# The last four attention steps written out, with the first feed-forward unit's pre-activations between them

## The chip, the cores and the metric

The kernel runs on one core of one Trainium2 chip. The metric is the device time of one execution in microseconds (us). The kernel before took 754.02 us, the median of 3 runs between 752.81 and 755.58.

## The reference

One decoder layer over `x` of shape (8, 128, 512): eight batches of 128 tokens with 512 features. Three blocks follow each other, each with a residual and a layer norm.

```
x = layernorm(x + self_attention(x))          # small, over the batch axis, returns x + message
x = layernorm(x + cross_attention(x, ctx))    # 32 query heads, 8 key/value heads of 128
x = layernorm(x + mixture(x))                 # 3 experts, the best 2 of each batch

cross_attention:  q = rmsnorm(x Wq);  k = rmsnorm(ctx Wk);  v = ctx Wv
                  scores = q k / sqrt(128) + mask;  p = softmax(scores);  out = (p v) Wo
mixture:          pre[e] = h w1[e] + b1[e];  act = tanh, gelu, silu for e = 0, 1, 2
                  expert[e] = act w2[e] + b2[e];  gates = softmax(h, ratio of two means of |h|)
                  sum of the two best experts, weighed by their gates
```

Four query heads share one key/value head, which makes eight groups of heads.

## The kernel before

Matrices are multiplied as sums of two halves: a tensor `t` is split into `t_hi` (a rounded copy) and `t_lo = t - t_hi`, and a product takes three matmuls (hi by hi, hi by lo, lo by hi). `_hi` is written by ScalarE (a copy) or by GpSimd, `_lo` by a subtraction on VectorE or GpSimd.

The cross attention runs in 64 steps, step `t = 8 g + b` for head group `g` and batch `b`; `LAST` is 63 and `NT` is 64. A step goes through all engines: TensorE multiplies the query projection three or four steps ahead (`queries`), and ScalarE, VectorE and GpSimd normalise it. It goes through DRAM and back to change its layout (`q_out`, `q_in` in SyncE's queue). TensorE makes the scores (`scores`); VectorE adds the mask and takes the row maximum; ScalarE takes exponentials (`exps`); VectorE the reciprocals (`row_recip`); ScalarE multiplies (`normalise`); VectorE reorders the probabilities into `p_b` (`block_probs`). They too go through DRAM and back (`p_out`, `p_in`) into `pt`, which ScalarE and VectorE split (`save_p`, `p_rest`: `pt_hi`, `pt_lo`). TensorE multiplies with the values (`attend`), ScalarE and VectorE split the result (`save_attention`, `attention_rest`: `at_hi`, `at_lo`), TensorE projects it (`project_out`), and VectorE adds it to `x1` (`add_o`). The scores tile `sx`, the split tiles and the bank of each product exist once, so a step's parts wait for those of the step before.

A batch has its whole cross attention after its step in group 7 (steps 56 to 63). Then VectorE takes statistics (`stats_when_added`), GpSimd the reciprocal root (`ln_rsqrt`), VectorE applies both (`ln_apply`), TensorE turns the result (`turn_x2`), and ScalarE and VectorE split it into `x2_hi` and `x2_lo` (`save_x2`, `x2_rest`).

The mixture runs in six units: half of the batches (four) by one expert. A unit has four pre-activations (`before_activation`, 12 matmuls each), four activations on ScalarE (`activate`, which also writes `hid_hi`), four subtractions (`hid_rest`), and 48 output matmuls (`output`). Unit 0 needs `x2` of batches 0 to 3 alone. The router's sums (`gates`, `row_sum`, `turn_gates`) stand around unit 0. The experts' weights are loaded by SyncE's queue (`load_ff`, 24 pieces of 256 KB through four slots) and split by GpSimd (`split_ff`).

Nothing is scheduled by a planner: each engine has one queue, and its order is the order of the calls written under `@block.sync`, `@block.gpsimd`, `@block.scalar`, `@block.vector` and `@block.tensor`. An engine waits at the head of its queue on semaphores, so what stands behind a waiting instruction waits too. Before the change the 64 steps are one loop on each engine, with `if i >= NT - 3` and the like for the turns and norms of the last steps, and the rest is written out behind it.

Of the kernel before, what the change touches and what calls it, by code (L numbers as in the profile page):

```python
# [169 lines left out]
def build(nc, x_nat, x_cols, x_rows, ctx_t, mask, wq_t, wkv_t, wo_t, qn_w, kn_w,  # L170
          gate_c, gate_last, gate_bias, w1, b1_t, w2, b2, out, q_dram, p_dram):
    with ExitStack() as stack:
# [133 lines left out]
        cur[0] = at["wv_hi"]  # L306
        y_raw = sb("y_raw", [P, 4, D])
        b2_b = sb("b2_b", [P, E, D])
        gt = sb("gt", [P, 43, B])
# [3 lines left out]
        assert cur[0] <= at["wv_lo"]  # L313
        cur[0] = at["v_all"]
        x2_hi = sb("x2_hi", [P, KT, T], F32R)
        x2_lo = sb("x2_lo", [P, KT, T], F32R)
        cur[0] = at["q_n"]
        hid_hi = sb("hid_hi", [P, KT, HALF_T], F32R)
        cur[0] = at["v_hi"]
        hid_lo = sb("hid_lo", [P, KT, HALF_T], F32R)  # L320
        cur[0] = at["sx"]
        hid = sb("hid", [P, 2, HALF_T])
        cur[0] = at["pt"]
        gates_t = sb("gates_t", [P, T])
# [1268 lines left out]
```

## Time and profile before

| | before |
|---|---|
| median of 3 runs | 754.02 us |
| profiled execution | 754.19 us |
| its span | 752.5 us |
| mean granted TensorE clock | 0.990 |
| TensorE busy | 719.1 us (96%) |
| VectorE busy | 519.8 us (69%) |
| ScalarE busy | 427.4 us (57%) |
| GpSimd busy | 357.0 us (47%) |

The span is the time from the first to the last instruction; the execution's own time is 1.7 us longer. A share is an average over stages: TensorE is busy throughout except in short stretches, and what such a stretch costs is read from its own rows. The granted clock is the share of TensorE's full speed that the chip allowed.

### The profile page before, as it was taken

To read this page: it belongs to the slowest core of one execution; us is meant where nothing else is said; L and a number is where in the kernel's file an instruction comes from. 1 tells how busy PE (TensorE), PEld (TensorE's weight loads), DVE (VectorE), ACT (ScalarE), POOL (GpSimd) and SP (SyncE) were. 2 spreads that over 40 slices of the span, in tenths; PEclk is the share of its full clock that TensorE was granted. 3 is DMA by queue.
4 is the path that set the end of the run, shared out by engine and by line. 5 is a ranking of instruction groups with operands and counts; after the bars stand their busy time and mean duration, and the time that the engine had idled before them with its cause. 6 is when DMAs were issued, how large, how long until landed. Compare 5 with 4: busy or idle time off the path is not lost.

```text
span 752.5 us, 12145 instructions
## 1 busy us (share of the span) xinstructions
PE 719.1 (96%) x3518; PEld 601.8 (80%) x3518; DVE 519.8 (69%) x970; ACT 427.4 (57%) x1692; POOL 357.0 (47%) x331
## 2 busy tenths in 40 slices
PE   6999999989999999999999999999997699999996
PEld 4788778878888888888888888888885487888885
DVE  6776623577778777877878778778786764483536
ACT  4465333557767767767767777776774453323220
POOL 5443431575565564564564564474255559600101
PEclk9999999999999999999999999999998899999999
DMA  8743001356566565565566566555553413200101
GB/s 268 236 141 98 29 28 57 114 169 199 168 196 204 171 197 186 181 190 191 175 203 197 176 190 198 185 186 168 180 182 117 160 49 109 60 1 1 57 0 56
DMA packets 115761, 106.74 MB, mean 142 GB/s; under 512 B 13424, under 2 KB 81520, under 8 KB 115696
## 3 DMA queue, kind: packets, MB, share of 16 engines
q1 hardware_dynamic: 115696, 105.97, 44.7%
q8 instruction: 28, 0.46, 0.3%
q14 instruction: 37, 0.30, 0.1%
HBM read 70.27 MB, written 35.65 MB: 141 GB/s over the span
## 4 chain that ended last, share of the span: by engine, by line
PE 84%; DVE 7%; DMA 2%; ACT 2%; issue 2%; SPq 1%; POOL 1%; POOLq 0%; DVEq 0%
PE bank L1264 14%; PE bank L1500 7%; PE bank L1435 7%; PE bank L1398 7%; PE bank L1436 7%; PE bank L1400 7%; PE bank L1399 7%; PE bank L1437 7%; PE bank L1413 7%; PE bank L1274 3%; PE bank L1276 3%; PE bank L1275 3%; PE bank L1307 1%; DMA p_dram<-p_b 1%; PE bank L1298 1%
## 5 line engine op out<-in xcount | busy, mean ns | idle before, releaser
L530 POOL TENSOR_TENSOR q_rstd<-q_ms,neghalf 128x4 f32<-128x4 f32 x64 | 64.5, 1008 | 182.0 <-DVE q_ms L1036 181.2
L787 ACT ACTIVATE sx<-sx,neg_max 128x128 f32<-128x128 f32 x256 | 99.8, 391 | 85.0 <-DVE neg_max L1074 85.0
L1435 PE MATMUL bank<-wo_hi,at_hi 128*128 128x512 f32 x256 | 106.8, 417 | 11.3 <-DVE at_lo L901 11.1
L1436 PE MATMUL bank<-wo_lo,at_hi 128*128 128x512 f32 x256 | 101.5, 396 | 0.0
L1437 PE MATMUL bank<-wo_hi,at_lo 128*128 128x512 f32 x256 | 101.1, 395 | 0.0
L795 ACT ACTIVATE sx<-sx,rsum 128x128 f32<-128x128 f32 x256 | 81.2, 390 | 3.3 <-DVE rsum L1078 3.3
L780 ACT ACTIVATE junk<-bank 128x128 f32<-128x128 f32 x256 | 66.5, 273 | 16.1 <-PE bank L1400 15.8
L901 DVE TENSOR_TENSOR pt_lo<-pt,pt_hi 128x512 fp32r<-128x512 f32 x64 | 51.3, 802 | 34.4 <-ACT pt_hi L693 33.9
L1413 PEld LDWEIGHTS bank<-k_t,q_t 128*128 128x128 f32 x512 | 67.4, 192 | 4.8
L1398 PE MATMUL bank<-wq_hi_a,x_hi 128*128 128x512 f32 x176 | 68.8, 391 | 1.5 <-DVE x_lo L901 1.5
L530 POOL TENSOR_TENSOR rstd<-ve,neghalf 128x1 f32<-128x1 f32 (+1 forms) x18 | 11.7, 652 | 122.5 <-DVE ve L1012 116.8
L1045 DVE TENSOR_TENSOR q_n<-bank,q_rstd 128x512 f32<-128x512 f32 x64 | 44.3, 692 | 36.6 <-POOL q_rstd L530 36.6
L1400 PE MATMUL bank<-wq_hi_a,x_lo 128*128 128x512 f32 x176 | 68.5, 389 | 0.0
L1399 PE MATMUL bank<-wq_lo_a,x_hi 128*128 128x512 f32 x176 | 68.5, 389 | 0.0
L1413 PE MATMUL bank<-k_t,q_t 128*128 128x128 f32 x512 | 67.8, 276 | 0.0
L1435 PEld LDWEIGHTS bank<-wo_hi,at_hi 128*128 128x128 f32 x256 | 49.1, 192 | 20.7 <-DVE at_lo L901 12.4
L693 ACT ACTIVATE pt_hi<-pt 128x512 fp32r<-128x512 f32 x64 | 40.2, 627 | 38.9 <-DMA pt<-p_dram 38.7
L1084 DVE STREAM_TRANSPOSE p_b<-sx 128x512 f32<-128x512 f32 x64 | 45.5, 711 | 21.5 <-ACT sx L795 21.0
L856 ACT ACTIVATE hid<-bank,b_sb 128x512 f32<-128x512 f32 x24 | 16.5, 689 | 72.9 <-PE bank L1264 69.6
L1437 PEld LDWEIGHTS bank<-wo_hi,at_lo 128*128 128x128 f32 x256 | 49.0, 191 | 10.6
L1436 PEld LDWEIGHTS bank<-wo_lo,at_hi 128*128 128x128 f32 x256 | 49.2, 192 | 8.1
L780 ACT ACTIVATION_READ_ACCUMULATOR junk<-bank 128x1 f32 x256 | 52.5, 205 | 0.0
(178 smaller groups left out, 1891.1 us busy)
## 6 DMA issues: line engine op xcount, KB each, us to landing
q_dram<-q_b SPq DMA_DIRECT2D x64, 256.0 KB, 2.2
q_t<-q_dram SPq DMA_DIRECT2D x256, 64.0 KB, 2.1
p_dram<-p_b SPq DMA_DIRECT2D x64, 256.0 KB, 2.3
pt<-p_dram SPq DMA_DIRECT2D x256, 64.0 KB, 2.0
raw<-wq_t SPq DMA_DIRECT2D x32, 256.0 KB, 3.1
raw<-wo_t SPq DMA_DIRECT2D x32, 256.0 KB, 2.9
raw<-w SPq DMA_DIRECT2D x24, 256.0 KB, 2.7
cols<-x_cols SPq DMA_DIRECT2D x8, 256.0 KB, 3.1
```

The source lines that it names most:

```text
L530: return pool.tensor_tensor(dst, src, neghalf[:, 0:n], ALU.pow)
L780: ins = act.activation(junk[:, bass.ts(h, P)], pb[Q_BANKS[t % 2]][:, bass.ts(h, P)], ACT.Square, accum_out=q_ss[:, t % 2, h:h + 1])
L787: ins = act.activation(sx[:, h, :], sx[:, h, :], ACT.Exp, bias=neg_max[:, h:h + 1], accum_out=esum[:, h:h + 1])
L795: ins = act.activation(sx[:, h, :], sx[:, h, :], ACT.Copy, scale=rsum[:, h:h + 1])
L1264: ins = pe.matmul(out_ap, w, m, start=(i == 0), stop=(i == n - 1))
L1398: pe.matmul(bank_, x_hi[:, k, tok], hi, start=(k == 0), stop=False)
L1399: pe.matmul(bank_, x_hi[:, k, tok], lo, start=False, stop=False)
L1400: ins = pe.matmul(bank_, x_lo[:, k, tok], hi, start=False, stop=(k == KT - 1))
L1413: ins = pe.matmul(pb[0][:, bass.ts(i, P)], q_t[:, t % 2, i, :], k_t[:, g, bass.ts(b, P)], start=True, stop=True)
L1435: pe.matmul(pb[4][:], at_hi[:, h, :], hi, start=(h == 0), stop=False)
L1436: pe.matmul(pb[4][:], at_hi[:, h, :], lo, start=False, stop=False)
L1437: ins = pe.matmul(pb[4][:], at_lo[:, h, :], hi, start=False, stop=(h == R - 1))
```

## The change

Three things change.

- **The loop of attention steps ends at step 59**, and steps 60 to 63 are written out on every engine. On TensorE the four pre-activations of unit 0 now stand between the attends and projections of steps 61 to 63, where they stood behind the attends of steps 62 and 63. The turns of `x2` for batches 0 to 3 stand around the projection of step 59 and the attend of step 60, `gates(0)` ahead of the last projection, and the turn of batch 7 and `gates(1)` between the outputs of unit 0. VectorE, ScalarE and GpSimd get matching orders. Pre-activations of unit 0 get four banks in place of two, and tiles move in memory so that they don't lie over those of the attention.
- **The weight loads are spread.** Four pieces were issued at step 58, two at 61, two at 62, and the rest after the steps. Now one is issued at step 52, one at 53, two at each of steps 59 to 63, and the rest after them. The split of the last values on GpSimd moves from step 60 to 59.
- **Unit 1**: two of its activations and subtractions stand ahead of the gate exponentials' part, two behind.

The core of the diff (tile moves, and lines that only rename, are left out):

```diff
-        GATE_BANKS = (3, 6)
+        GATE_BANKS = (0, 6)
...
-        X2_BANKS = (7, 7, 2, 7, 2, 7, 2, 6)
+        X2_BANKS = (7, 2, 3, 5, 2, 2, 2, 6)
...
+        PRE_BANKS = [(1, 3, 5, 7)] + [(0, 1, 0, 1)] * (2 * E - 1)
...
@@ SyncE
-                if i == NT - 6:
+                if i == NT - 12:
                     sp.wait_ge(s.wq_lo_done, 4 * G)
+                    load_ff(0, 1)
+                if i == NT - 11:
+                    load_ff(1, 2)
+                if i == NT - 5:
                     sp.wait_ge(s.wo_lo_done, 4 * G)
-                    load_ff(0, 4)
-                if i == NT - 3:
-                    load_ff(4, 6)
-                if i == NT - 2:
-                    load_ff(6, 8)
+                    load_ff(2, 4)
+                if i >= NT - 4:
+                    n = 4 + 2 * (i - NT + 4)
+                    load_ff(n, n + 2)
             sp.wait_ge(s.s_done, NT)
-            load_ff(8, 24)
...
+            load_ff(12, 24)
@@ GpSimd
-            for i in range(NT):
+            for i in range(NT - 4):
...
-                if j == 4:
+                if j == (3 if last else 4):
...
-                if last and j >= 3:
-                    if j == 4:
-                        pool.wait_ge(s.q_done, NT)
-                        split_ff(0, 1)
-                    if j >= 5:
-                        split_ff(2 * j - 9, 2 * j - 7)
-                    ln_rsqrt(3 + j - 3, j - 3)
...
+            ln_rsqrt(3, 0)
+            queries_rsqrt(LAST)
+            pool.wait_ge(s.q_done, NT)
+            split_ff(0, 4)
+            ln_rsqrt(4, 1)
+            ln_rsqrt(5, 2)
+            ln_rsqrt(6, 3)
+            split_ff(4, 6)
+            ln_rsqrt(7, 4)
+            split_ff(6, 8)
             ln_rsqrt(8, 5)
@@ ScalarE, behind the loop
+            exps(LAST - 2)
+            act.wait_ge(s.v_lo_done, 2 * G)
+            save_x2(0)
+            normalise(LAST - 2)
+            save_p(LAST - 3)
+            save_x2(1)
+            save_attention(LAST - 3)
+            save_x2(2)
+            save_x2(3)
+            exps(LAST - 1)
+            normalise(LAST - 1)
             activate(0, 0)
+            save_p(LAST - 2)
+            save_attention(LAST - 2)
+            exps(LAST)
+            normalise(LAST)
+            activate(0, 1)
+            save_x2(4)
+            save_p(LAST - 1)
+            save_attention(LAST - 1)
+            activate(0, 2)
+            row_sum(0)
+            row_sum(1)
+            save_x2(5)
+            activate(0, 3)
             save_p(LAST)
...
@@ VectorE, behind the loop (score_head(t): masked add and row maximum)
+            score_head(LAST - 2)
+            ln_apply(3, 0)
+            add_o(LAST - 5)
+            attention_rest(LAST - 4)
...
+            score_head(LAST - 1)
+            add_o(LAST - 3)
+            stats_when_added(4)
+            row_recip(LAST - 1)
+            block_probs(LAST - 1)
+            hid_rest(0, 0)
+            p_rest(LAST - 2)
+            attention_rest(LAST - 2)
+            score_head(LAST)
             ln_apply(7, 4)
             add_o(LAST - 2)
+            stats_when_added(5)
+            row_recip(LAST)
+            block_probs(LAST)
+            hid_rest(0, 1)
+            x2_rest(4)
             p_rest(LAST - 1)
...
@@ TensorE, behind the loop
+            scores(LAST - 3)
+            project_out(LAST - 6)
+            attend(LAST - 5)
+            scores(LAST - 2)
+            project_out(LAST - 5)
+            attend(LAST - 4)
+            turn_x2(0)
+            project_out(LAST - 4)
+            scores(LAST - 1)
+            turn_x2(1)
+            attend(LAST - 3)
+            turn_x2(2)
+            turn_x2(3)
+            project_out(LAST - 3)
+            scores(LAST)
+            before_activation(0, 0)
+            attend(LAST - 2)
+            before_activation(0, 1)
             project_out(LAST - 2)
-            turn_x2(3)
+            turn_x2(4)
             attend(LAST - 1)
-            before_activation(0, 0)
+            before_activation(0, 2)
             project_out(LAST - 1)
-            turn_x2(4)
+            turn_x2(5)
+            before_activation(0, 3)
             attend(LAST)
-            before_activation(0, 1)
+            turn_x2(6)
+            gates(0)
             project_out(LAST)
-            turn_x2(5)
-            before_activation(0, 2)
-            turn_x2(6)
-            before_activation(0, 3)
-            turn_x2(7)
-            gates(0)
-            gates(1)
-            pe.wait_ge(s.gates_saved, 1)
-            pe.wait_ge(s.o_added, NT)
+            pe.wait_ge(s.act_done, KT)
...
+                        if unit == 0 and m == 1:
+                            turn_x2(7)
+                        if unit == 0 and m == 2:
+                            gates(1)
+                        if unit == 0 and m == 3:
```

Three places of the queues follow. Line numbers differ between the two kernels, since the written-out lists add lines; `x_76` is `x1`, the residual, and `x_lo` is `x2_lo` here.

VectorE between the masked add of step 61 (`sx`, not shown) and that of step 62. Before, in the loop, from the reciprocal of step 61 on:

```order
L1078 RECIPROCAL rsum<-esum 128x4
L1094 TENSOR_TENSOR x_76<-x_76,bank 128x512
L1017 TENSOR_SCALAR x_76<-x_76,mv,rstd 128x512
L901 TENSOR_TENSOR at_lo<-bank,at_hi 128x512
L1084 STREAM_TRANSPOSE p_b<-sx 128x4x4x32
L901 TENSOR_TENSOR pt_lo<-pt,pt_hi 128x512
L1010 BN_STATS bn<-x_76 128x6
L1011 BN_AGGR mv<-bn 128x2
L1012 TENSOR_SCALAR ve<-mv 128x1
L901 TENSOR_TENSOR x_lo<-bank,x_hi 128x4x128
L1069 TENSOR_TENSOR sx<-bank,mask_sb 128x512
```

After, from the second application of a norm on (ahead of it stand the reciprocal of step 61, an addition, `at_lo` and two sets of statistics):

```order
L1040 TENSOR_SCALAR x_76<-x_76,mv,rstd 128x512
L1117 TENSOR_TENSOR x_76<-x_76,bank 128x512
L924 TENSOR_TENSOR pt_lo<-pt,pt_hi 128x512
L1033 BN_STATS bn<-x_76 128x6
L1034 BN_AGGR mv<-bn 128x2
L1035 TENSOR_SCALAR ve<-mv 128x1
L1107 STREAM_TRANSPOSE p_b<-sx 128x4x4x32
L924 TENSOR_TENSOR x_lo<-bank,x_hi 128x4x128
L1040 TENSOR_SCALAR x_76<-x_76,mv,rstd 128x512
L924 TENSOR_TENSOR x_lo<-bank,x_hi 128x4x128
L1040 TENSOR_SCALAR x_76<-x_76,mv,rstd 128x512
L924 TENSOR_TENSOR at_lo<-bank,at_hi 128x512
```

Step 61's `p_b` stood ahead of step 60's `pt_lo` and stands behind it now; four subtractions for `x2_lo` and two more norms stand ahead of step 62's masked add, where one of each stood.

GpSimd from the root for the queries of step 63 on. Before:

```order
L530 TENSOR_TENSOR q_rstd<-q_ms,neghalf 128x4
L537 TENSOR_TENSOR v_hi<-v_all,ones 128x512
L539 TENSOR_TENSOR v_lo<-v_all,v_hi 128x512
L537 TENSOR_TENSOR w_hi_136<-raw,ones 128x512
L539 TENSOR_TENSOR w_lo_137<-raw,w_hi_136 128x512
L530 TENSOR_TENSOR rstd<-ve,neghalf 128x1
```

After:

```order
L532 TENSOR_TENSOR q_rstd<-q_ms,neghalf 128x4
L539 TENSOR_TENSOR w_hi_136<-raw,ones 128x512
L541 TENSOR_TENSOR w_lo_137<-raw,w_hi_136 128x512
L539 TENSOR_TENSOR w_hi_136<-raw,ones 128x512
L541 TENSOR_TENSOR w_lo_137<-raw,w_hi_136 128x512
L539 TENSOR_TENSOR w_hi_136<-raw,ones 128x512
L541 TENSOR_TENSOR w_lo_137<-raw,w_hi_136 128x512
L539 TENSOR_TENSOR w_hi_136<-raw,ones 128x512
L541 TENSOR_TENSOR w_lo_137<-raw,w_hi_136 128x512
L532 TENSOR_TENSOR rstd<-ve,neghalf 128x1 x3
```

Four splits of weights stand ahead of the root for batch 1, where one stood, and the values' split is gone from there.

ScalarE from the exponentials of step 62 to the normalisation of step 63. Before:

```order
L787 ACTIVATE sx,esum<-sx,neg_max 128x128 x4
L693 ACTIVATE at_hi<-bank 128x512
L795 ACTIVATE sx<-sx,rsum 128x128 x4
L693 ACTIVATE pt_hi<-pt 128x512
L693 ACTIVATE x_hi<-bank 128x4x128
L813 ACTIVATE junk,row_abs<-x_76 128x512
L787 ACTIVATE sx,esum<-sx,neg_max 128x128 x4
L693 ACTIVATE at_hi<-bank 128x512
L795 ACTIVATE sx<-sx,rsum 128x128 x4
```

After:

```order
L791 ACTIVATE sx,esum<-sx,neg_max 128x128 x4
L799 ACTIVATE sx<-sx,rsum 128x128 x4
L851 ACTIVATE hid_151<-bank,b_sb 128x512
L697 ACTIVATE hid_hi<-hid_151 128x512
L697 ACTIVATE pt_hi<-pt 128x512
L697 ACTIVATE at_hi<-bank 128x512
L791 ACTIVATE sx,esum<-sx,neg_max 128x128 x4
L799 ACTIVATE sx<-sx,rsum 128x128 x4
```

The activation of unit 0 and its copy (`hid`, `hid_hi`) stand ahead of step 61's `pt_hi` now.

## Rows read from the trace of the kernel before

**Rows 1.** Windows: length; busy us of PE, PEld, DVE, ACT, POOL; clock; DMA.

```profile
549.60:600.03 50.43, 38.11 (x167) 30.85 (x165) 37.24 (x70) 28.07 (x103) 29.15 (x28) 0.86 0.47 147
600.03:636.96 36.93, 35.61 (x171) 27.79 (x172) 22.30 (x39) 14.55 (x30) 27.01 (x25) 1.00 0.28 90
636.96:752.50 115.54, 109.52 (x483) 90.05 (x481) 63.26 (x124) 32.30 (x47) 19.27 (x19) 1.00 0.09 32
```

**Rows 2.** The chain of waits: start, duration, what it was.

```profile
560.83 5.34 DMA p_dram<-p_b
...
566.19 0.33 SPq L437
...
569.46 0.64 ACT pt_hi L693
...
570.81 0.61 DVE bn L1010
...
571.75 0.70 DVE sx L1069
...
637.12 10.88 PE bank L1264 x48
```

**Rows 3.** SyncE's queue in order of time: start, issuing time, transfers.

```profile
557.01 1.83 SPq L421 DMA_DIRECT2D q_t<-q_dram  x4
558.93 1.80 SPq L444 DMA_DIRECT2D raw<-w  x4
```

**Rows 4.** DMA issues of the whole page: size and median us to landing.

```profile
p_dram<-p_b SPq DMA_DIRECT2D x64, 256.0 KB, 2.3
...
raw<-w SPq DMA_DIRECT2D x24, 256.0 KB, 2.7
```

**Rows 5.** GpSimd in order of time: two weight splits begin.

```profile
572.42 1.04 POOL L537 TENSOR_TENSOR w_hi<-raw,ones 128x512 fp32r<-128x512 f32 x1
...
574.77 1.04 POOL L537 TENSOR_TENSOR w_hi<-raw,ones 128x512 fp32r<-128x512 f32 x1
```

**Rows 6.** VectorE in order of time; the idle time before an instruction in brackets.

```profile
563.24 0.71 DVE L1052 STREAM_TRANSPOSE q_b<-q_n 128x512 f32<-128x512 f32 x1
...
579.41 0.68 DVE L1069 TENSOR_TENSOR sx<-bank,mask_sb 128x512 f32<-128x512 f32 x1
...
583.20 0.54 DVE L1017 TENSOR_SCALAR x<-x,mv,rstd 128x512 f32<-128x512 f32 x1
...
584.88 1.52 DVE L901 TENSOR_TENSOR pt_lo<-pt,pt_hi 128x512 fp32r<-128x512 f32 x1
...
591.72 1.15 DVE L1017 TENSOR_SCALAR x<-x,mv,rstd 128x512 f32<-128x512 f32 x1
```

**Rows 7.** ScalarE in order of time.

```profile
564.12 1.26 ACT L795 ACTIVATE sx<-sx,rsum 128x128 f32<-128x128 f32 x4
...
582.88 1.27 ACT L795 ACTIVATE sx<-sx,rsum 128x128 f32<-128x128 f32 x4
...
603.85 0.69 ACT L856 ACTIVATE hid<-bank,b_sb 128x512 f32<-128x512 f32 x1 [2.21 <-PE bank L1264]
...
605.11 0.62 ACT L693 ACTIVATE pt_hi<-pt 128x512 fp32r<-128x512 f32 x1
```

**Rows 8.** TensorE in order of time: projections, attends, a turn, unit 1.

```profile
584.40 0.50 PE L1435 MATMUL bank<-wo_hi,at_hi 128*128 128x512 f32 x1 [1.01 <-DVE at_lo L901]
...
587.25 0.39 PE L1264 MATMUL bank<-pt_hi,v_hi 128*128 128x512 f32 x1
...
593.52 0.79 PE L1435 MATMUL bank<-wo_hi,at_hi 128*128 128x512 f32 x1 [4.99 <-DVE at_lo L901]
...
598.49 0.60 PE L1379 MATMUL bank<-ident,x 128*128 128x128 f32 x4
...
606.67 0.48 PE L1264 MATMUL bank<-pt_hi,v_hi 128*128 128x512 f32 x1
...
636.96 0.39 PE L1264 MATMUL bank<-x_hi,w_hi 128*128 128x512 f32 x1
```

More of the change, by code:

```diff
@@ L305, in build, with over @@
         place(at["wv_lo"], 2, w2_hi, w2_lo, "w2")
[L306 to L309, printed above, removed]
+        def over(name, where, shape, dt=F32):
+            cur[0] = at[where]
+            return sb(name, shape, dt)
+        x2_hi = over("x2_hi", "v_all", [P, KT, T], F32R)
+        x2_lo = sb("x2_lo", [P, KT, T], F32R)
+        hid_hi = over("hid_hi", "q_n", [P, KT, HALF_T], F32R)
+        hid = [over(f"hid{i}", w, [P, HALF_T]) for i, w in enumerate(("wq_hi4", "wq_lo4"))]
+        hid_lo = [over(f"hid_lo{i}", w, [P, HALF_T], F32R) for i, w in enumerate(("v_hi", "v_lo", "wq_hi5", "wq_lo5"))]
+        y_raw = [over(f"y_raw{i}", w, [P, D]) for i, w in enumerate(("wo_hi0", "wo_lo0", "wo_hi1", "wo_lo1"))]
+        b2_b = [over(f"b2_b{i}", w, [P, D]) for i, w in enumerate(("sx", "pt_hi", "pt_lo"))]
+        gt = over("gt", "p_b", [P, 43, B])
         onehot = sb("onehot", [P, 2, E, B])
@@ L312, in build @@
         coef = sb("coef", [P, E, B])
[L313 to L324, printed above, removed]
+        assert cur[0] <= at["pt"]
+        gates_t = over("gates_t", "pt", [P, T])
         pb = [bank(f"bank{i}") for i in range(8)]
@@ L824, in _ @@
                     save_values(j)
-            for i in range(NT):
+            for i in range(NT - 4):
                 if i + 3 < NT:
@@ L1105, in stats_when_added @@
                 ln_stats(b)
-            for i in range(NT):
-                b = i - NT + 5
+            for i in range(NT - 4):
                 scores(i)
@@ new lines, in score_head @@
+            def score_head(t):
+                scores(t)
+                if t == LAST - 3:
+                    mean_q(LAST)
+                row_max(t)
+            score_head(LAST - 3)
+            norm_q(LAST)
+            block_q(LAST)
+            row_recip(LAST - 3)
+            add_o(LAST - 6)
+            attention_rest(LAST - 5)
+            block_probs(LAST - 3)
+            p_rest(LAST - 4)
+            score_head(LAST - 2)
+            ln_apply(3, 0)
+            add_o(LAST - 5)
+            attention_rest(LAST - 4)
@@ new lines, in _ @@
+            stats_when_added(1)
+            row_recip(LAST - 2)
+            stats_when_added(2)
+            ln_apply(4, 1)
+            add_o(LAST - 4)
+            p_rest(LAST - 3)
+            stats_when_added(3)
+            block_probs(LAST - 2)
+            x2_rest(0)
+            ln_apply(5, 2)
+            x2_rest(1)
+            ln_apply(6, 3)
+            attention_rest(LAST - 3)
+            x2_rest(2)
+            x2_rest(3)
+            score_head(LAST - 1)
+            add_o(LAST - 3)
@@ L1184, in _ @@
             dve.tensor_tensor(gt[:, 4:7, :], gt[:, 19:22, :], over_e(22), ALU.subtract).then_inc(s.g_sub, 1)
-            for m in range(KT):
-                hid_rest(1, m)
+            hid_rest(1, 0)
+            hid_rest(1, 1)
             dve.wait_ge(s.g_exp, 1)
@@ L1242, in _ @@
                 for t in range(4):
-                    ins = weigh(unit, t, b2_b[:, unit % E, :])
+                    ins = weigh(unit, t, b2_b[unit % E][:])
                 link(ins)
@@ L1451, in _ @@
             pe.wait_ge(s.consts, 2)
-            for i in range(NT):
+            for i in range(NT - 4):
                 scores(i)
@@ L1542, in _ @@
                         pe.wait_ge(s.hid_lo_done, KT * unit + m + 1)
-                        for t in range(4):
+                        for t in ((0, 2, 3, 1) if unit == 0 and m == 0 else range(4)):
+                            if unit == 0 and m == 0 and t == 1:
+                                pe.wait_ge(s.o_added, NT)
                             output(e, m, t, m == KT - 1)
-                        if unit == 0 and m == 0:
+                        if unit == 0 and m == 1:
[3 more added lines that the diff above has]
+                        if unit == 0 and m == 3:
                             pe.wait_ge(s.row_sums, B)
```

111 lines of the change are left out of this document (49 added, 62 removed).

## The prediction

> **What bounds the kernel now.** I read the windows by stage first. From 636.96 us, where TensorE begins the second feed-forward unit, to the end, and between 600.03 and 636.96, TensorE is busy nearly all the time at a granted clock of 1.00; between 549.60 and 600.03 it is busy 38.1 of 50.4 us at 0.86 [rows 1]. This seam is what the change edits. The chain of waits shows how it opens: the probabilities of step 59 take 5.34 us to reach DRAM, and VectorE comes to the masked add of step 61 only at 571.75 [rows 2]. In SyncE's queue four weight loads stand right ahead of that transfer, 1.80 us of issuing [rows 3], where the median landing of such a store is 2.3 us [rows 4]. TensorE's own rows show what it lacks from then on: at_lo, the low half of an attention output, up to 4.99 us at a time [rows 8].
>
> TensorE has the same work in both kernels. From the masked scores of step 60, at about 559.1, to unit 1 that is, at 0.227 a matmul (10.88 / 48 [rows 2]), 11 groups of 12 (29.9), 48 outputs (10.9), six attends (4.1), two gates (3.6), and some 8.4 of scores, transposes and means: 57 us in a stretch of 77.9. Up to 21 us could go. Whether they do depends on the chain from softmax to softmax, as every queue runs in order; I follow it in the trace's time.
>
> **Step 60 to the masked add of step 62.** Without the four loads, step 59's probabilities are back some 4.5 us earlier (1.8 + 5.34 - 2.3, less what SyncE waits elsewhere), and the masked add of step 61 comes at about 567.3. But VectorE's new order puts step 61's reordering (p_b) behind the subtraction for step 60's probabilities (pt_lo) and two sets of statistics, and these come late by two ways that meet:
> - The round trip. Step 60 is normalised by 564.12 + 1.26 = 565.4 [rows 7] and its p_b ends at 566.1. In SyncE's queue the query gather (1.83 [rows 3]) and two loads (0.9) stand behind a query store at 564.0, where the last q_b ends [rows 6], so the store of p is issued at 567.2. With two loads ahead I take 3.8 us to land, between 2.3 [rows 4] and 5.34; from the first gather of p to pt_hi it is 569.46 - 566.19 = 3.3 [rows 2]: 574.3, and 0.65 for pt_hi, 575.0.
> - The reciprocal roots. GpSimd now does four weight splits ahead of the roots for batches 1 to 3. The loads of the third and fourth are issued at 566.3, land 2.7 us later [rows 4], and a split is 574.77 - 572.42 = 2.35 [rows 5]: 573.7, the root 0.5, then VectorE's LayerNorm 0.5 and an addition 0.6: 575.4.
>
> So pt_lo runs from 575.4 to 576.1, statistics take 571.75 - 570.81, about 1.0 [rows 2], and p_b 0.7: it ends at 577.7, and the 4.5 us are spent. Behind it VectorE has five subtractions of 0.6 and two LayerNorm applications ahead of step 62's masked add. An application takes 0.54 us, and 1.15 where GpSimd splits a weight [rows 6]. That is 4.1 to 5.3, so the add is at 581.8 to 583.0; I take 582.6, as two splits run then. Before it was 579.41 [rows 6].
>
> Here a rule speaks against the change. By the Trainium skill ("SBUF — State Buffer", section "Who interferes with whom"), a VectorE instruction with two SBUF inputs, or in a two-port mode, and a GpSimd instruction shut each other out for a whole instruction. By that rule each such meeting could cost up to one split instruction, where the rows show 0.6 (LayerNorm) to 0.9 us (pt_lo, 1.52 us beside a split); the time it gives is the last rival below.
>
> **Step 62 to attend(61).** From the masked add to the end of the normalisation it is 582.88 + 1.27 - 579.41 = 4.7 [rows 6, 7]: 587.3. ScalarE's new order then has the first activation, 605.11 - 603.85 = 1.26 [rows 7], ahead of step 61's pt_hi, whose data has lain ready since 577.7 + 2.3 + 3.3 = 583.3. With pt_hi 0.65, hid_lo and pt_lo (0.6 to 1.5 each), attend(61) starts at 590.7 at full clock, against 587.25 [rows 8].
>
> **attend(61) to attend(62).** TensorE: attend 0.7, the second pre-activation 2.7, the output projection of step 61 2.7. VectorE now adds that projection and takes statistics before the reciprocal of step 63: 0.6 + 1.0 + 0.2. ScalarE: normalise 1.27, activation 1.26, x2_hi 0.5, pt_hi 0.65; VectorE pt_lo 0.7; handovers some 0.5. Sum 12.8, as long as before (587.25 [rows 8] to 600.03, where the second window of [rows 1] begins), but TensorE has 6 us of nothing in it.
>
> **attend(62) to attend(63).** 0.7 + 2.7 + 2.7 + 0.4 + 2.7 = 9.2 on TensorE; then step 63's pt_lo stands behind the fourth activation (1.4), hid_lo (0.7 to 1.4) and a LayerNorm application (0.5 to 1.2), itself 0.7: 3.5 to 4.6, I take 4.1. Sum 13.3; before 606.67 - 600.03 = 6.6 [rows 8].
>
> **attend(63) to unit 1.** Here is the gain: attend 0.7, turn 0.4, gates 1.8, a wait for at_lo 0.4, projection 2.7, outputs 10.9, turn 0.4, gates 1.8, means and small turns 1.2: 20.3, against 636.96 - 606.67 = 30.3 [rows 8].
>
> At full clock: 590.7 + 12.8 + 13.3 + 20.3 = 637.1 against 636.96; nothing moves.
>
> **The clock.** Behind the idle 4.99 us the next 12 matmuls take 598.49 - 593.52 = 4.97, the 1.2 GHz level; behind a wait of 1.01 they take 587.25 - 584.40 = 2.85 [rows 8]. One such drop costs 2.1 us. The new order leaves TensorE four idle stretches: before the projection of step 60 (it works some 2 of 7 us), before attend(61) (3 us), attend(62) (6 us) and attend(63) (4 us). I charge 2.1 for the first and third, and 1.2 and 1.3 for the others, whose length no row shows (0 and 2.1 are the ends): 6.7 us.
>
> **Behind it and ahead.** The gate chain starts later against TensorE, and ScalarE loads two more activation tables ahead of the third activation of unit 1, which TensorE needs only 16.3 us into that unit (six groups of 2.72). The last 14 splits, 33 us, begin 12 us before unit 1 and end 21 us into it. I count 0, with 0 to 1 as ends; the 115.5 us behind 636.96 stay [rows 1]. The two loads moved to steps 52 and 53 each stand ahead of one store of p; a quarter of the 3.0 us that four of them cost is 0.8 each, and TensorE bounds those steps: 0, with 0 to 1.5. Buffers and banks that change cost nothing of their own.
>
> **Sum.** 637.1 + 6.7 = 643.8, 6.8 later than 636.96. The profiled execution took 754.19 (span 752.5, 1.7 around it), 0.2 above the median of the three runs, 754.02. Forecast 754.2 + 6.8 = 761.0. Lower end: no meeting with a split, no drop of the clock, a landing of 2.3: attend(61) at 589.0, unit 1 at 635.2: 752.4. Upper end: four full drops, every meeting paid, 5.34 for the landing: about 768.
>
> **Rivals.**
> - The clock holds. If the four stretches cost nothing, because transposes and single attends break them up, the sum at full clock stands: 754.3, no change. For it: the wait of 1.01 us that cost no clock. Against it: the drop behind 4.99 us, and a stretch of six.
> - Softmax keeps its pace, faster. If steps 61 to 63 follow each other as before (the masked add of step 62 7.7 us behind that of 61), attend(63) stays near 606.7 and the shorter rest of 20.3 puts unit 1 at 627.0: 744.2. It decides from attend(63) ahead of 616.7. For it: TensorE loses 10 us of work behind attend(63), and step 61 starts 4.5 us early. Against it: pt_lo ahead of p_b in step 61, and an activation ahead of pt_hi in steps 61 and 62, each a fixed place in a queue.
> - Shut out for whole instructions, slower still. Six of VectorE's instructions on the chain can meet a split: LayerNorm for batches 2, 3 and 6, two hid_lo, pt_lo of step 61. The sum holds about 2.2 us for them; at a split instruction's mean of 1.1 each they cost 6.6: 765.4. The 0.6 to 0.9 of [rows 6] speak against it.
>
> **Chances.** Forecast 0.52 (its own range 757 to 767), clock holds 0.24, softmax keeps its pace 0.18, shut out 0.06. A measurement of this kernel cannot tell less than 0.5%, 3.8 us, from no change. Faster 0.18; same 0.24 and 0.03 from the forecast's lower edge, 0.27; slower 0.55. The range runs from 748, into the faster case, to 768.
>
> **What would show it.** Right: the store of p of step 59 lands within 2.5 us and step 61's masked add is at about 567; its p_b ends near 578 all the same, behind pt_lo; step 62's masked add at 582 to 583; attend(61) at 591 to 594, attend(62) 13 to 14 us later with 6 us of idle TensorE before it, attend(63) another 13 to 16; from there 20 to 22 us to unit 1; the granted clock well under 1 in two to four stretches between 575 and 625. Wrong: attend(63) before 612, or a clock near 1.00 throughout. If the rest behind attend(63) is over 23 us, the late gates or turns have cost what I put at nothing.

## The result and the profile after

The changed kernel takes 772.26 us (median of 4 runs, 770.43 to 773.58) against 753.41 for the kernel before on the same chip: 1.0242 times as long, 95% interval 1.0216 to 1.0267. It is slower, as forecast, but by 18.9 us and not by 6.8, and outside the range. The profiled run took 773.58 (span 771.9).

The windows of the changed kernel, cut where TensorE begins the scores of step 60, attend(61), attend(62), attend(63), unit 1, and at the end [rows 1]:

```profile
core 0: us, PE busy (x) PEld busy (x) DVE busy (x) ACT busy (x) POOL busy (x), PEclk, DMA share, GB/s
561.66:599.16 37.50, 25.86 (x119) 20.39 (x117) 29.41 (x53) 17.80 (x61) 23.07 (x23) 0.88 0.41 131
599.16:614.22 15.06, 8.87 (x31) 6.96 (x31) 7.00 (x13) 5.73 (x17) 2.81 (x3) 0.73 0.19 60
614.22:628.97 14.75, 10.97 (x43) 8.66 (x44) 6.28 (x11) 6.30 (x13) 2.81 (x3) 0.85 0.27 78
628.97:651.41 22.44, 22.44 (x99) 16.23 (x99) 4.95 (x8) 8.38 (x20) 11.71 (x11) 0.88 0.20 55
651.41:771.90 120.49, 111.83 (x484) 91.14 (x482) 78.32 (x137) 33.90 (x47) 28.13 (x27) 0.98 0.12 38
```

The first number behind each window is its length. Before, the same legs were 28.13, 12.78, 6.64, 30.29 and 115.54 (from the starts in [rows 1] and [rows 8], and 559.12 for the scores). So 9.4, 2.3 and 8.1 us are lost up to attend(63), 7.9 are won back up to unit 1, and 4.95 are lost behind it, where the forecast had nothing. The other 2.5 us lie ahead of the scores of step 60. 1.8 of them are there at step 50 already, ahead of any instruction that the change moves; over the profiled runs of all the kernels below the scores of step 50 start between 487.7 and 490.7, so this part is the scatter of runs. The remaining 0.75 arises between steps 50 and 60, which take 70.26 us in the two kernels with the loads together and 70.3 to 71.3 in those with the loads spread.

What TensorE waited for between 561 and 690 us, the three long waits one by one, and three pieces of the chain of waits, which answer [rows 8] and [rows 2]:

```profile
engine line waited for: us in total, times, longest us
PE bank L1326 <- DVE pt_lo L924: 15.2, 4, 6.2
PE bank L1501 <- DVE at_lo L924: 3.4, 2, 2.4
PE bank L1445 <- DVE x L1040: 3.1, 2, 2.3
PE bank L1564 <- DVE hid_lo L924: 2.6, 2, 2.1
```

```profile
599.16 0.79 PE L1326 MATMUL bank<-pt_hi,v_hi 128*128 128x512 f32 x1 [4.44 <-DVE pt_lo L924]
614.22 0.79 PE L1326 MATMUL bank<-pt_hi,v_hi 128*128 128x512 f32 x1 [6.19 <-DVE pt_lo L924]
628.97 0.80 PE L1326 MATMUL bank<-pt_hi,v_hi 128*128 128x512 f32 x1 [3.77 <-DVE pt_lo L924]
```

```profile
594.75 0.70 ACT hid L851
595.47 0.64 ACT hid_hi L697
596.14 1.30 DVE hid_lo L924
597.44 1.68 DVE pt_lo L924
599.16 5.71 PE bank L1326 x15
...
614.22 5.06 PE bank L1326 x15
...
628.97 1.65 PE bank L1326 x3
```

The long waits that were for at_lo are now for pt_lo, the low half of the returned probabilities. The chain shows the activation of the first pre-activation, its rounding and its hid_lo in a row ahead of pt_lo(61), although step 61's probabilities were fetched from 584.85 on. And each attend starts slowly: the instruction behind its three matmuls starts 1.44 or 1.45 us after the first of them, where that takes 0.68 at full clock (3 x 0.227).

### The profile page after: what moved, and what is told of

It is laid out like the page before. It is cut to its first block, busy times and chain, and to the rows that moved or that the text cites. A ratio compares the mean times of both kernels' runs of the same rounds, so it can differ in the third digit from the quotient of the medians.

```text
span 771.9 us, 12142 instructions
## 1 busy us (share of the span) xinstructions
PE 727.9 (94%) x3518; PEld 606.5 (79%) x3518; DVE 528.6 (68%) x970; ACT 431.8 (56%) x1694; POOL 356.4 (46%) x331
## 4 chain that ended last, share of the span: by engine, by line
PE 75%; DVE 10%; SPq 4%; DMA 4%; issue 2%; ACT 2%; POOL 2%; POOLq 0%; DVEq 0%
PE bank L1326 11%; PE bank L1501 6%; PE bank L1502 6%; PE bank L1503 6%; PE bank L1464 6%; PE bank L1466 6%; PE bank L1465 6%; PE bank L1479 6%; PE bank L1564 6%; PE bank L1336 3%; PE bank L1338 3%; PE bank L1337 3%; DMA p_dram<-p_b 2%; DVE x L1285 2%; SPq L421 2%
```

## The experiments

All times are medians, with the ratio to the kernel before in the same series and its interval. The kernel before took 753.41 to 754.68 in these series, so medians of different series compare to about 1.3 us. The legs come from the starts of TensorE's rows in each profiled run, as above; such a run can lie some us off its median, most in comb (751.24, the fastest of ten).

| kernel | scores(60) to attend(61) | to attend(62) | to attend(63) | to unit 1 | to the end | median us, ratio |
|---|---|---|---|---|---|---|
| before | 28.13 | 12.78 | 6.64 | 30.29 | 115.54 | 753.41, 1 |
| changed | 37.50 | 15.06 | 14.75 | 22.44 | 120.49 | 772.26, 1.0242 |
| before_loads | 30.75 | 8.44 | 6.67 | 30.32 | 115.58 | 753.80, 1.0002 (0.9983 to 1.0022) |
| pt61 | 32.37 | 13.16 | 14.85 | 22.54 | 120.49 | 765.65, 1.0165 (1.0127 to 1.0203) |
| pt6162 | 31.33 | 9.58 | 16.45 | 22.69 | 120.42 | 762.98, 1.0134 (1.0101 to 1.0167) |
| fill | 37.28 | 13.11 | 13.42 | 20.48 | 118.86 | 765.27, 1.0157 (1.0132 to 1.0182) |
| g_pool | 37.54 | 15.46 | 18.06 | 22.42 | 115.63 | 770.11, 1.0225 (1.0179 to 1.0271) |
| g_pool2 | 37.77 | 15.52 | 16.52 | 21.64 | 115.64 | 769.12, 1.0206 (1.018 to 1.0232) |
| gate_order | 37.08 | 15.11 | 14.75 | 22.43 | 121.24 | 772.04, 1.0223 (1.0188 to 1.0258) |
| loads_together | 39.52 | 14.66 | 16.32 | 21.64 | 120.38 | 773.75, 1.0243 (1.0204 to 1.0282) |
| comb_q | 32.66 | 9.93 | 11.15 | 23.01 | 120.45 | 759.46, 1.0072 (1.0051 to 1.0093) |
| comb | 31.39 | 9.58 | 10.00 | 24.88 | 115.65 | 756.16, 1.0029 (1.0009 to 1.0049) |
| rewrite | 29.11 | 11.29 | 9.81 | 22.82 | 115.61 | 750.22, 0.995 (0.9933 to 0.9967) |
| rewrite_fill | 28.83 | 9.72 | 9.84 | 22.82 | 115.64 | 748.50, 0.9918 (0.9893 to 0.9943) |

**1. Places in the queues (pt61, pt6162).** On ScalarE and VectorE, step 61's probabilities move ahead of what they stood behind:

```diff
 exps(LAST - 1)
+save_p(LAST - 2)
 normalise(LAST - 1)
 activate(0, 0)
-save_p(LAST - 2)
```
```diff
 score_head(LAST - 1)
+p_rest(LAST - 2)
 add_o(LAST - 3)
 ...
 hid_rest(0, 0)
-p_rest(LAST - 2)
```

> The changed kernel, with ScalarE's pt_hi(61) ahead of the normalising of step 62 (before, behind it and behind the activation of the first pre-activation), and VectorE's pt_lo(61) ahead of the add of o(60) (before, behind p_b(62) and the first hid_lo). Theory 1, the fixed places in the two queues make attend(61) late: its idle of 4.44 goes whole (the data of pt(61) were issued at 584.9, over 10 us ahead of pt_hi(61) at 596.0), attend(61) starts at about 594.7 instead of 599.2 and at full clock, which saves up to another 2.3; everything behind hangs on it, so the time comes to 765 to 768, by 4.4 to 6.7 below 772.3. Theory 2, what is late behind is not attend(61): the lead is lost again at attend(62), whose pt_hi(62) stands behind the reciprocal of step 63 and the add of o(61), or behind unit 1's start: 770 to 773. Theory 3, the splits on GpSimd stretch pt_lo wherever it stands (1.74 for 0.68): 771 to 772.

Measured: 6.6 us less, and the leg to attend(61) is 5.13 shorter; attend(61) starts without any idle time ahead of it, and the leg behind it is 1.90 shorter. Theory 1 holds. The same for step 62:

```diff
 exps(LAST)
+save_p(LAST - 1)
 normalise(LAST)
 activate(0, 1)
 save_x2(4)
-save_p(LAST - 1)
```
```diff
 ln_apply(7, 4)
+p_rest(LAST - 1)
 add_o(LAST - 2)
 ...
 x2_rest(4)
-p_rest(LAST - 1)
```

> As the run before it, and the same for step 62: pt_hi(62) ahead of the normalising of step 63, pt_lo(62) ahead of the add of o(61). Theory 1, fixed places: the idle of 6.19 ahead of attend(62) goes as well, down to what DMA needs (pt(62) is issued 2.0 us after its store and lands some 2 us later, about 2 us ahead of the end of turn_x2(4)), with its share of the clock drop (about 1.7): 6 to 8 us more, 757 to 761. Theory 2, the lead is lost at attend(63) or behind unit 1's start, where GpSimd's splits end at 674.9 whatever the tensor engine does: 766 to 770.

Measured: 2.7 us less again, and not 6 to 8. The leg to attend(62) falls by 3.58, but attend(63) still waits 3.76 (3.77 before), and project_out(62) now waits 2.76 for at_lo. The time lies between the ranges of the two theories: part of the lead is lost one step on, as theory 2 has it.

**2. The clock (fill).** Matmuls that nothing reads stand in the three gaps:

```diff
 before_activation(0, 0)
+fill(3, 19)
 attend(LAST - 2)
 ...
 turn_x2(4)
+fill(5, 26)
 attend(LAST - 1)
 ...
 before_activation(0, 3)
+pe.wait_ge(s.act_done, 1)
+fill(1, 15)
 attend(LAST)
```

> The changed kernel with 19, 26 and 15 matmuls on TensorE in place of its idle of 4.44, 6.19 and 3.77 us ahead of attend(61), attend(62) and attend(63); they write banks that are about to be overwritten and nothing reads them. Theory 1, the granted clock falls in these gaps and is paid behind them: from attend(61) to project_out(61) 5.55 us for 15 matmuls that take 3.4 at full clock, from attend(62) to project_out(62) 4.90 for the same 3.4, from attend(63) to project_out(63) 5.51 for about 3.3; with the gaps filled these 5.8 us go: 766 to 767.5. Theory 2, the drops lie beside waits and the next wait takes them up: 770 to 772. Theory 3, the fill does not hold the clock or runs past the gaps: 772 to 775.

Measured: 7.0 less, a little under theory 1's range. attend(61) comes hardly earlier (37.28 us behind the scores of step 60 for 37.50), as it waits for the same data; what gets shorter is what stands behind each gap. The windows of this run from attend(61) on:

```profile
596.13:609.24 13.11, 12.83 (x58) 10.27 (x58) 7.02 (x13) 5.74 (x17) 2.84 (x3) 1.00 0.23 69
609.24:622.66 13.42, 13.00 (x59) 10.45 (x59) 6.31 (x11) 6.31 (x13) 2.85 (x3) 1.00 0.29 93
622.66:643.14 20.48, 20.31 (x99) 15.08 (x99) 4.95 (x8) 8.38 (x20) 11.72 (x11) 1.00 0.17 53
643.14:762.00 118.86, 110.23 (x484) 90.01 (x482) 78.31 (x137) 33.95 (x47) 28.14 (x27) 0.99 0.12 39
```

The granted clock (the number behind the last count) is 1.00 in all three legs, where it was 0.73, 0.85 and 0.88. The legs are 1.95, 1.33 and 1.96 shorter, 5.2 in all, near the 5.8 of theory 1; the other 1.6 lie behind unit 1.

**3. Behind unit 1: the splits or the order (g_pool, g_pool2, gate_order).** GpSimd alone gets another order. In the changed kernel one weight split stands between two reciprocal roots, and GpSimd waits 10.97, 12.00 and 11.99 us for the roots, so that its last nine splits run behind unit 1's start.

```diff
 ln_rsqrt(8, 5)
-split_ff(8, 9)
+split_ff(8, 12)
 ln_rsqrt(9, 6)
-split_ff(9, 10)
+pool.wait_ge(s.s_done, NT)
+split_ff(12, 17)
 ln_rsqrt(10, 7)
 ...
```

> The changed kernel with GpSimd's queue alone in another order: weight pieces 8 to 11 all stand ahead of root 9 (before, piece 8 ahead of root 9, piece 9 ahead of root 10, the others behind), pieces 12 to 16 between roots 9 and 10 (before, behind). GpSimd waits 10.97, 12.00 and 11.99 us for roots 8 to 10 in the changed kernel; the pieces fill that. Theory 1, the splits that run until unit 1's start plus 23.5 stretch VectorE's gate operations (0.8 to 1.3 us each, for 0.17 to 0.2 before) and make unit 2 late: the splits end near 656 instead of 674.9, coef comes at unit 1's start plus 20 instead of 24, and the stretch from unit 1 to the end goes from 120.5 back to 115.5 to 117: 767 to 769. Theory 2, the 4.95 come of the order alone (hid_lo of unit 1's pieces 2 and 3 stand behind the gate arithmetic): the stretch stays at 119.5 to 120.5, 771 to 773. Theory 3, the splits only move ahead to stretch pt_lo and x2_lo there: the loss comes back in front of unit 1, 772 to 775.

Measured: the stretch behind unit 1 falls to 115.63, nearly all of the 4.95. But the leg to attend(63) is 3.3 longer, and the median falls by 2.2 only, which the intervals of the two ratios do not tell from nothing; it lies between the ranges of theories 1 and 2, and the loss ahead is what theory 3 has. The reading rests on the legs. g_pool2 puts pieces 8 and 9 ahead of root 9 and 10 to 13 behind it:

```diff
 ln_rsqrt(8, 5)
-split_ff(8, 9)
+split_ff(8, 10)
 ln_rsqrt(9, 6)
-split_ff(9, 10)
+split_ff(10, 12)
+pool.wait_ge(s.s_done, NT)
+split_ff(12, 14)
 ln_rsqrt(10, 7)
 ...
```

> The changed kernel with GpSimd's queue alone in a third order: pieces 8 and 9 ahead of root 9 (piece 8 alone in the changed kernel, 8 to 11 in the first trial), pieces 10 to 13 between roots 9 and 10. The first trial took the stretch behind unit 1's start from 120.5 to 115.6, but scores(60) to unit 1 from 89.75 to 93.48, since root 9 stood behind pieces 10 and 11, whose loads come late. Theory 1, both hold: the stretch behind comes to 115.6 to 117 and the one ahead stays at 89 to 90.5, so the time is 4 to 5 below 772.3, 767 to 768.5. Theory 2, every split that is moved ahead costs VectorE there what it saves behind: 770 to 772.

Measured: 115.64 behind, and 16.52 ahead of attend(63); 769.12 lies between the two ranges. My reason, a late root, was wrong: in g_pool GpSimd itself waits 2.54 us for root 9's input. The idle time of attend(63) is 5.55 us for 3.77 in g_pool2, and 5.56 in g_pool, because the splits now run beside the two instructions ahead of it, here VectorE in g_pool2 (0.54 and 0.68 us in the changed kernel):

```profile
626.44 1.26 DVE L1040 TENSOR_SCALAR x<-x,mv,rstd 128x512 f32<-128x512 f32 x1
627.62 1.75 DVE L924 TENSOR_TENSOR pt_lo<-pt,pt_hi 128x512 fp32r<-128x512 f32 x1
```

The other 1.5 us of g_pool's longer leg stand behind attend(62): its three matmuls and the 12 of the next pre-activation take 6.41 us there, 4.87 in g_pool2 and 4.90 in the changed kernel, behind waits of 6.44, 6.44 and 6.19. So a split costs VectorE wherever the two meet on the path; the order of GpSimd's queue chooses where. The rival, that the order of hid_lo and gate arithmetic made the 4.95:

```diff
 hid_rest(1, 1)
+hid_rest(1, 2)
+hid_rest(1, 3)
 dve.wait_ge(s.g_exp, 1)
 ...
-hid_rest(1, 2)
-hid_rest(1, 3)
 dve.wait_ge(s.picked, 1)
```

> The changed kernel with hid_lo(1,2) and hid_lo(1,3) on VectorE ahead of the gate arithmetic behind the gate exponential (in the kernel before all four stood there); GpSimd's order is the changed kernel's. Theory 1, the 4.95 behind unit 1's start come of the splits beside the gate arithmetic: its operations still take 0.8 to 1.3 us each, coef still comes at unit 1's start plus 24, unit 2's outputs still wait for the weighing and its hid_lo, and the stretch from unit 1 to the end stays at 119.5 to 120.5: 771 to 773. Theory 2, the order of hid_lo makes it: the stretch falls to 115.5 to 117.5 and the time to 767 to 769.5.

Measured: 772.04, and 121.24 behind unit 1, a little more than theory 1 gave it. The order is not it. VectorE's gate arithmetic in the changed kernel, then GpSimd at the same time, then VectorE in g_pool:

```profile
661.05 0.20 DVE L1249 RECIPROCAL gt<-gt 128x8 f32<-128x8 f32 x1
661.29 0.83 DVE L1250 TENSOR_TENSOR gt<-gt 128x24 f32<-128x24 f32 x1
662.15 0.95 DVE L1253 TENSOR_TENSOR gt<-gt 128x8 f32<-128x8 f32 x1
...
665.60 1.27 DVE L1260 TENSOR_SCALAR gt<-gt 128x8 f32<-128x8 f32 x1
...
671.22 0.18 DVE L1269 TENSOR_REDUCE gt<-gt 128x8 f32<-128x24 f32 x1
671.44 1.12 DVE L1268 TENSOR_TENSOR gt<-onehot,gt 128x24 f32<-128x24 f32 x1
...
675.39 0.18 DVE L1279 TENSOR_TENSOR coef<-choice 128x24 f32<-128x24 f32 x1
```

```profile
660.46 1.62 POOL L541 TENSOR_TENSOR w_lo<-raw,w_hi 128x512 fp32r<-128x512 f32 x1
662.04 1.04 POOL L539 TENSOR_TENSOR w_hi<-raw,ones 128x512 fp32r<-128x512 f32 x1
...
665.54 1.30 POOL L541 TENSOR_TENSOR w_lo<-raw,w_hi 128x512 fp32r<-128x512 f32 x1
```

```profile
662.12 0.18 DVE L1249 TENSOR_TENSOR gt<-gt 128x24 f32<-128x24 f32 x1
662.34 0.17 DVE L1252 TENSOR_TENSOR gt<-gt 128x8 f32<-128x8 f32 x1
...
672.92 0.40 DVE L1276 TENSOR_TENSOR choice<-bank,gt 128x24 f32<-128x24 f32 x2 [5.06 <-PE bank L1615]
673.36 0.18 DVE L1278 TENSOR_TENSOR coef<-choice 128x24 f32<-128x24 f32 x1
```

Read the ends. The product of 24 columns that starts at 661.29 ends at 662.12, right behind the split that ends at 662.08; the comparison of 8 columns behind it starts at 662.15, just behind the start of the next split, and ends at 663.10, right behind its end (663.08); L1260 starts 0.06 behind a split of 1.30 us and takes 1.27. The reciprocal and the reduction beside splits keep their 0.20 and 0.18. Small operations that fall between two splits keep their 0.15 to 0.17. With the splits gone (in g_pool the last ends at 658.04) the same operations take 0.16 to 0.18. VectorE's chain to coef then has 5.06 us to spare against TensorE's choice product; in the changed kernel it has none, and coef comes 23.98 us behind unit 1's start; in g_pool it is 20.39.

**4. The loads (before_loads, loads_together).** The kernel before with the first four weight loads spread as in the changed kernel, and the changed kernel with the four together again at step 58:

```diff
-if i == NT - 6:
+if i == NT - 12:
     sp.wait_ge(s.wq_lo_done, 4 * G)
+    load_ff(0, 1)
+if i == NT - 11:
+    load_ff(1, 2)
+if i == NT - 5:
     sp.wait_ge(s.wo_lo_done, 4 * G)
-    load_ff(0, 4)
+    load_ff(2, 4)
```

> The kernel before, with the spread of the first four weight loads alone (pieces 0 and 1 at steps 52 and 53, pieces 2 and 3 at step 59; all four were at step 58). Theory 1, the store of p(59), which took 5.34 us behind the loads, takes 2.2 and the 3.1 us reach the end: 750 to 751. Theory 2, they are hidden or paid back, since the loads at 52 and 53 now delay steps 52 to 60 by the 0.7 to 1.6 that the changed kernel shows there: 752 to 754.5.

> The changed kernel with the first four weight loads put back together behind the return of p(58), as in the kernel before. Theory 1, the spread of the loads helped as the prediction has it: the store of p(59) takes 5 us again instead of 2.2, attend(59), x2 turn 0 and the rest of the way to attend(61) come 2 to 3 us later: 774 to 775.5. Theory 2, the early loads at steps 52 and 53 cost as much as the spread saves, or the store is hidden behind other waits on that way: 771 to 773; scores(60) then starts up to 0.7 earlier after its step 50 than in the changed kernel (71.0 us for ten steps there).

Measured: 753.80 for the first, no difference and in theory 2's range, and 773.75 for the second, between the two ranges, with a ratio that cannot be told from the changed kernel's. In the traces the spread does what it says: the masked add of step 61 comes 13.24 us behind the scores of step 60 with the loads together and 10.19 with them spread, and attend(61) is 2.0 earlier. But VectorE comes to step 60's own masked add 1.65 later (3.14 for 1.49), and none of it is seen in the medians. What it is worth at the end stays open within some 3 us.

**5. All of it (comb_q, comb, rewrite, rewrite_fill).** comb_q extends experiment 1 to step 63, and on VectorE moves the reciprocals and p_b of steps 62 and 63 ahead too; comb adds GpSimd's order of g_pool2. VectorE's part for step 62:

```diff
 score_head(LAST - 1)
-add_o(LAST - 3)
-stats_when_added(4)
 row_recip(LAST - 1)
+p_rest(LAST - 2)
 block_probs(LAST - 1)
+add_o(LAST - 3)
+stats_when_added(4)
 hid_rest(0, 0)
-p_rest(LAST - 2)
 ...
```

> The changed kernel with the queues of ScalarE and VectorE reordered for all of the last three steps: pt_hi(61), pt_hi(62) and pt_hi(63) each ahead of the normalising or activation that they stood behind; on VectorE the reciprocal of steps 62 and 63, pt_lo and p_b ahead of the add of o and the LayerNorm statistics. Theory 1, fixed places: TensorE's idle ahead of attend(61), (62) and (63) and ahead of project_out(62) falls below 1 us each, so that the legs from scores(60) on are about 29.5, 9.5, 10 and 21 (37.5, 15.1, 14.8 and 22.4 in the changed kernel), with 120.5 behind: with scores(60) at 559 to 561 the time is 750 to 756. Theory 2, one of these data really comes late (store and return of p, or the at_lo behind them), and the idle only changes its place: 757 to 762, as with the two earlier moves alone (763.0).

> The run before it (queues of ScalarE and VectorE) with GpSimd's third order as well. Theory 1, the two losses are independent: 4 to 5 below the run before it, 745 to 752. Theory 2, with the steps 5 us shorter the splits have no idle left to fill, run until unit 1's start plus 18 or more again and stretch the gate arithmetic: 1 to 3 below it, or none.

Measured: 759.46 and 756.16. The legs to attend(62) and attend(63) are near the expected 9.5 and 10 (9.93 and 11.15, then 9.58 and 10.00), but the first is 32.66 and 31.39 for 29.5, and the fourth 23.01 and 24.88 for 21, as TensorE waits 2.28 and 3.01 us for the turn of x2(6). The medians lie 3.5 and 4.2 above the ranges of theory 1, and comb_q's in that of theory 2: part of the idle time changed its place. The step from the one to the other is 3.3, between comb's two theories; the stretch behind unit 1 is 4.8 shorter, so GpSimd's part there stays when the rest gets shorter. For rewrite, the queues of TensorE, ScalarE and VectorE from step 60 on were put in the order of need, with GpSimd's order of g_pool2. On TensorE:

```diff
 attend(LAST - 3)
-turn_x2(2)
-turn_x2(3)
 project_out(LAST - 3)
 scores(LAST)
+turn_x2(2)
+turn_x2(3)
+attend(LAST - 2)
 before_activation(0, 0)
-attend(LAST - 2)
-before_activation(0, 1)
 project_out(LAST - 2)
-turn_x2(4)
 attend(LAST - 1)
+before_activation(0, 1)
+turn_x2(4)
 ...
```

> The same work, with GpSimd's third order, and TensorE's, ScalarE's and VectorE's queues written anew from step 60 on: whatever step t's scores, probabilities and products wait for stands ahead of everything that does not (on TensorE project_out(60) and the scores of step 63 ahead of the turns of x2(2) and x2(3), attend(61) and attend(62) ahead of the pre-activations 0 and 1, the turn of x2(6) behind project_out(63); on VectorE p_b(61) ahead of the LayerNorm of batch 1, the masked add of step 62 ahead of x2_lo(0), p_b(62) ahead of the LayerNorm of batch 3, and so on; on ScalarE the exponentials of step 62 ahead of x2_hi(2)). Theory 1, what the changed kernel lost ahead of unit 1 was fixed places alone: with the store and return of p at 2.0 and some 4 us no leg waits over 1 us, the legs from scores(60) are about 25, 7.5, 9 and 21, and 115.6 behind: 738 to 745, under the kernel before. Theory 2, TensorE now waits for the return of p or for at_lo at each of the three steps, with a clock drop behind each: legs of 30, 10, 10 and 22, 750 to 757, no better than the kernel before.

rewrite_fill adds matmuls in five gaps, one of them so:

```diff
 attend(LAST - 3)
+fill(1, 5)
 project_out(LAST - 3)
```

> The version with all queues written anew, with 9, 5, 3, 7 and 5 matmuls that nothing reads in its idle ahead of project_out(58) (2.35 us), project_out(60) (1.41), attend(61) (0.79), the first pre-activation (1.65) and attend(62) (1.38). Theory 1, each of these gaps is followed by matmuls at 0.43 us (project_out(60) takes 4.44 us and the first pre-activation 4.41 where 12 matmuls at full clock take 2.75): filled, these 3.3 us and some 1.5 behind the first gap go, 745 to 747.5. Theory 2, with short gaps the drops come of something else or the next wait takes them up: 749 to 751.

Measured: 750.22 and 748.50, 0.5% and 0.8% under the kernel before, with intervals clear of no change, so both beat both kernels; neither reaches what theory 1 gave it (738 to 745, and 745 to 747.5). 750.22 is in theory 2's range: the first two legs of rewrite are 29.11 and 11.29 for 25 and 7.5, with waits of TensorE of up to 2.35 us for p, for at_lo and for x2_lo. 748.50 lies between the two ranges. The fill takes only 1.7 of the 4.8 us that I had put down to the clock; the first leg, which waits for data in any case, gets 0.28 shorter, the second 1.57. The twelve runs of rewrite spread over 5.17 us at mean clocks of 0.987 to 0.994, the six of rewrite_fill over 0.66 at 0.997 to 0.999. The windows of rewrite_fill:

```profile
559.85:588.68 28.83, 24.17 (x123) 18.81 (x121) 24.65 (x46) 16.29 (x58) 16.90 (x18) 1.00 0.52 165
588.68:598.40 9.72, 9.41 (x39) 7.17 (x40) 7.58 (x15) 5.14 (x16) 5.91 (x6) 1.00 0.34 108
598.40:608.24 9.84, 9.84 (x48) 8.14 (x48) 7.71 (x11) 3.10 (x6) 6.75 (x6) 1.00 0.37 108
608.24:631.06 22.82, 22.82 (x115) 17.33 (x112) 8.84 (x15) 13.18 (x31) 21.16 (x19) 1.00 0.34 93
631.06:746.70 115.64, 109.66 (x484) 90.16 (x482) 71.16 (x137) 33.95 (x47) 19.01 (x20) 0.99 0.09 32
```

## Why the prediction was wrong in size, step by step

The forecast was 761.0, the median 772.26, the profiled run 773.58. The 12.6 us between the forecast and this run are, leg by leg (forecast legs 33.7, 14.0, 15.4, 21.6 and 115.5, from the prediction's own starts and clock charges): 2.5 ahead of the scores of step 60 (1.8 of them scatter), 3.8 up to attend(61), 1.1 up to attend(62), 0.65 less up to attend(63), 0.85 up to unit 1, and 4.95 behind it.

- **"Behind it and ahead … I count 0, with 0 to 1 as ends": this failed most.** The prediction had the splits end 21 us into unit 1 (it was 23.5) and gave them no price there. They cost 4.95: against g_pool the gate arithmetic ends 3.6 us later, unit 2's outputs start 3.08 later behind a wait for hid_lo of 2.06 and then take 12.61 us for 10.88, at a granted clock of 0.86 behind that wait. g_pool takes it away with GpSimd's order alone (115.63); gate_order shows that the order on VectorE is not the cause. Where the splits end 5 to 14 us behind unit 1's start (g_pool, g_pool2, comb, rewrite, the kernel before), the stretch is 115.5 to 115.7. The activation tables, which the prediction also put at nothing there, cost nothing that shows: g_pool loads the same ones.
- **"Shut out for whole instructions", which I gave 0.06:** as a mechanism it is what the gate arithmetic shows, at a place where the prediction did not look. The rows with 0.6 to 0.9 us of delay [rows 6] were read as speaking against it, and that reading was wrong. The two splits beside them, in the kernel before, are these:

```profile
584.82 1.04 POOL L537 TENSOR_TENSOR w_hi<-raw,ones 128x512 fp32r<-128x512 f32 x1 [2.92 <-DMA raw<-w]
591.54 1.04 POOL L537 TENSOR_TENSOR w_hi<-raw,ones 128x512 fp32r<-128x512 f32 x1 [1.13 <-DMA raw<-w]
```

VectorE's instructions start 0.06 and 0.18 us behind them, when 0.98 and 0.86 of the split are left, and are delayed by 0.84 and 0.61: most of what is left of the split. The rival's price of 1.1 for each of six meetings is not what the trace shows ahead of unit 1 (next point). By the Trainium skill ("SBUF — State Buffer", section "Who interferes with whom"), a VectorE instruction with two SBUF inputs contends with GpSimd's reads, a two-port mode holds the shared pair for a whole instruction, and a reduction on this chip never contends. The trace agrees: beside splits up to 1.27 us for products, comparisons and scalings of 8 to 24 columns, 0.18 for the reductions.

- **The size of the meetings ahead of unit 1.** I had about 2.2 us in the sum. Between the scores of step 60 and attend(63) seven instructions of the changed kernel were stretched (pt_lo(59) 1.71, two LayerNorms 1.14 and 0.89, hid_lo 1.30, 0.85 and 1.24, pt_lo(61) 1.74), 4.4 us over their usual 0.54 and 0.68, 0.63 each. Five of them, 3.7 us, stand in the first leg; no run takes them out alone.
- **The lead of step 61.** Right: the store of step 59's p takes 2.2 us for 5.34 [rows 2]. Mis-sized: the masked add of step 61 is 10.19 us behind the scores of step 60, not 8.2. With the loads at steps 52 and 53, priced at 0, step 60's own masked add is 1.65 later than in loads_together. Step 60's store of p is then issued 10.0 us behind the scores of step 60 and not 8.1, and its return up to pt_hi takes 4.9 us for the 3.3 of the forecast.
- **Fixed places in the queues.** Right in mechanism: p_b(61) behind pt_lo and the statistics, pt_hi(61) and pt_hi(62) behind an activation, about 6 us of idle time ahead of attend(62) (6.19). pt61 shows that 5.1 us of the first leg hung on the places of pt_hi(61) and pt_lo(61).
- **The 3.8 of the first leg, added up.** The masked add of step 62 stands 26.2 us behind the scores of step 60, not 23.5: 2.7, nearly all of it there at step 60's pt_lo already, which starts 18.8 behind them and not 16.3. From that add to the end of the normalisation it is 6.5 us, not 4.7. The reciprocal of step 62 stands behind the add of step 60's output and its statistics; the forecast counted these for step 63 alone. That add waits for the projection of step 60, whose 12 matmuls take 4.41 us for 2.75:

```profile
591.11 0.69 DVE L1117 TENSOR_TENSOR x<-x,bank 128x512 f32<-128x512 f32 x1 [1.88 <-PE bank L1503]
...
592.85 0.17 DVE L1101 RECIPROCAL rsum<-esum 128x4 f32<-128x4 f32 x1
```

So the forecast's 2.1 for that gap comes to 1.8 here. From the normalisation to attend(61) it is 4.8, not 3.4: 1.4, with hid_lo and pt_lo stretched by 0.6 and 1.1. Together 5.9, less the 2.1 charged: 3.8.

- **The clock.** 6.7 us were charged, 2.1 of them for a gap in the first leg, and 4.6 for those ahead of the three attends. The fill shows 1.95, 1.33 and 1.96 behind these three, 5.2 in all, and 1.6 more in unit 2. The sum of the three was near, and partly by luck: singly 1.2, 2.1 and 1.3 had been charged. The gap ahead of the projection of step 60 was not tried alone.
- **attend(63) to unit 1.** 20.3 at full clock; the fill has 20.48 there.
- **The rivals.** "The clock holds" is out: three legs ran at 0.73 to 0.88. "Softmax keeps its pace" (744.2) was out for this order and nearly there for another: rewrite_fill has the masked add of step 62 19.1 us behind the scores of step 60 for 26.2, and takes 748.50.

## What to carry to other kernels

When two chains are woven into one, write each queue in the order in which the slower chain needs its pieces: here one copy and one subtraction in another place were worth 6.6 us. Follow a helper engine's queue to its end: work that stands between two waits on it moves with these waits, and a chain of tiny operations that meets it later can pay for most of a whole instruction, again and again. When TensorE must wait, price the time behind the gap as well as the gap.
